# A two-stage graph attention kernel: first block reordered, first groups of a layer built on the layer's own maximum, row additions moved to VectorE

## The chip, the cores and the metric

One Trainium2 chip, one NeuronCore. The metric is the device time of one execution in microseconds. The kernel before took 690.02 us, median of 3 runs (689.08 to 692.15).

## The reference

N = 4096 nodes, 64 channels, an N x N 0/1 adjacency `adj` (int32, 64 MB). Cut to what matters:

```
h = relu(layernorm(x))
x = x + gat(h, slope 0.01, W0) + bias        # layer 0
h = relu(layernorm(x)); h0 = h
for i in 0, 1:                               # layers 1 and 2
    h = 0.2*h0 + 0.8*elu(gat(h, slope 0.2, W[i]))
x = x + concat(h0, h1, h2) @ mlp_w + mlp_b
gat(h): Wh = h @ W;  e = leaky_relu(u_i + v_j)  where adj, else -inf
        softmax over j, then @ Wh
```

## The kernel before

Exp of a leaky ReLU is one of two products of a row factor and a column factor; which one depends on the sign of u_i + v_j. So the attention matrix is never formed. For each sign the kernel multiplies a 0/1 mask by a column-scaled copy of `Wh` (tile `Y`, `Yodd` or `room`, each value split into three bf16 parts: high, mid, low), and scales the rows of the sums (`S`) by `ac`.

A layer is 8 blocks of 512 rows (`pair`, `u`), and a block is 8 groups `g` of 512 columns. For each group:

- ScalarE makes the signs of u + v: 4 instructions (L746); in layers 1 and 2 it makes 3 and VectorE one (`own_signs`, L1141). `signs` has 4 slots, so ScalarE can run four groups ahead.
- VectorE makes the mask of negative sums (`neg_of`, L1312) and that of the others (`positive`, L1292).
- TensorE multiplies both by the group's column copies: 32 matmuls (L511), 256 in a block. A later group of the same block may wait for its column copy too.

In layer 0 the adjacency also comes in: SP issues 64 transfers of 1 MB into four stages, each after the group four before it was converted. VectorE converts most (L935), ScalarE five of 16 (L776); pairs are then joined (L944, L947). Conversions run 9 groups ahead of use.

**Order.** Every engine's order is written by hand; semaphores tie them together. Between two groups VectorE does the work of the block before: `rows(s)` for s = 0 to 8 (sum S, scale, divide, add, layer-norm statistics), then `next_h`. In layer 0 the statistics go to GpSimd, which adds epsilon (L629) and takes the power -1/2 (L631); `next_h` on VectorE then writes `hn` (L1250) for TensorE to turn.

**Column copies.** A copy of group m goes product (VectorE L1023 or GpSimd) to high (ScalarE L762), rest (VectorE L1029), mid (ScalarE L767), low (VectorE L1034 in layer 0, GpSimd L647 after), each step needing the one before. In layer 0 they are built during the first block. For layers 1 and 2, groups 0 to 4 are built a layer ahead on a maximum of their own (`q_of`) and rescaled (L1049) by `factor` once the layer's maximum is known. Groups 5 to 7 (`EARLY` = 5) are built at the turn, share one column maximum and are rescaled too. Groups 0 to 3 (`NEAR` = 4) are multiplied ahead of the turn on a provisional scale; the sums of the first block are then scaled (L1120 on VectorE, L835 on ScalarE) and the copies scaled again (`rescale_again`, L1058) for the blocks after the first.

**The turn into a layer.** VectorE: the maximum over all columns (L1128), group 5 to 7's maximum and three small operations (L1010 to L1013), the exchange over TensorE, the factors, `after_factors`, then `first_of_layer(g)` for g = 5, 6, 7. ScalarE: exps of groups 5 to 7, signs, highs and mids, then the exp of `ac` (L862) and the fetch of the next block's row terms `U` (L729), whose two slots each hold one block. In layer 0 that fetch is issued in the first block at g = 6.

**The start.** Four quarters of x: VectorE's statistics, GpSimd's rstd, then normalising, quarters 0 and 1 on ScalarE (L790), 2 and 3 on VectorE (L982, L984). Attention columns come over TensorE into `rhs` (L1001), which each block's projection needs; they stand behind the fourth quarter's statistics. After the layer's maximum: `convert_and_join(6)`, product of group 0, `convert_and_join(7)`, rest of group 0, product of group 1, then the blocks.

## Time and profile before

| | |
|---|---|
| median of 3 runs | 690.02 us |
| the profiled execution's own time | 692.58 us |
| its span (first to last instruction) | 690.7 us, 1.9 us less |
| mean granted clock of TensorE | 0.973 of full speed |
| TensorE busy | 597.5 us (87%) |
| VectorE busy | 596.1 us (86%) |
| ScalarE busy | 520.6 us (75%) |
| GpSimd busy | 78.3 us (11%) |

Layer 0 runs to about 283 us, layer 1 to about 482 us, layer 2 to the end. A row of the timeline gives the start, the length, the engine, the line, output and input tiles with their sizes and the number of instructions merged; in brackets stands the idle time before it and what ended it.

### The profile page before, as it was taken

Reading aid. Unit: us, or ns where it says so; the run is one execution under the profiler, and the core shown is the slowest. Engines: PE = TensorE matmul, PEld = TensorE weight load, DVE = VectorE, ACT = ScalarE, POOL = GpSimd, SP = SyncE. Lnnn points to the kernel's source line nnn. Section 1 sums busy time; section 2 is a strip of 40 time slices with the busy share of each in tenths; the row PEclk is TensorE's granted clock in tenths of the full one; section 3 lists DMA queues with packets and bytes.
Section 4 is the critical chain, followed back from the end, with each engine's and each line's share of the span. In section 5 each row is a group of like instructions: output and inputs, shape, how many; then the busy total and the mean of one; then the engine's idle time right before and its main releaser. Section 6 shows DMA issues by size and latency. Waiting matters only on the chain.

```text
span 690.7 us, 16459 instructions
## 1 busy us (share of the span) xinstructions
PE 597.5 (87%) x6515; PEld 568.1 (82%) x6515; DVE 596.1 (86%) x1368; ACT 520.6 (75%) x929; POOL 78.3 (11%) x79
## 2 busy tenths in 40 slices
PE   3647779969798878979999999969889999999975
PEld 2546779969787867869999999968879999999965
DVE  5898899999999987899789999988898877887672
ACT  4679889979979997658776788788666767566850
POOL 5000010121413212020011112110010000000000
PEclk9999999999999998999999999999989999999999
DMA  9984798869796500000000000000010000000000
GB/s 315 341 354 174 243 356 306 333 255 355 294 334 258 191 2 17 1 17 17 18 16 2 17 17 17 1 17 1 2 32 1 25 25 24 3 24 24 9 1 17
DMA packets 16200, 76.96 MB, mean 111 GB/s; under 512 B 3002, under 2 KB 4346, under 8 KB 7930
## 3 DMA queue, kind: packets, MB, share of 16 engines
q1 hardware_dynamic: 11776, 69.34, 26.4%
q10 hardware_dynamic: 4346, 6.56, 3.2%
q8 instruction: 52, 0.85, 0.5%
q14 instruction: 26, 0.21, 0.1%
HBM read 74.79 MB, written 1.10 MB: 110 GB/s over the span
## 4 chain that ended last, share of the span: by engine, by line
PE 51%; DVE 23%; ACT 14%; issue 7%; DMA 2%; POOL 2%; ACTq 0%; DVEq 0%; POOLq 0%
PE ps L511 46%; ACT signs L746 11%; PE ps L468 3%; DVE room L1312 3%; DVE room L1292 3%; DVE S L1202 2%; DMA U<-u_rows_dram 2%; ACT oddbits L776 2%; DVE yf L1029 1%; DVE num L1216 1%; PE ps L454 1%; DVE yf L1023 1%; DVE S L1207 1%; POOL small L631 1%; DVE mask L935 1%
## 5 line engine op out<-in xcount | busy, mean ns | idle before, releaser
L746 ACT ACTIVATE signs<-U,vc 128x512 int8<-128x512 f32 x672 | 421.7, 711 | 15.1 <-DMA U<-u_rows_dram 6.4
L511 PE MATMUL ps<-Y,room 128*128 128x195 bf16 x4096 | 377.5, 253 | 50.3 <-DVE room L1292 22.9
L511 PEld LDWEIGHTS ps<-Y,room 128*128 128x128 fp8e4 x4096 | 359.1, 99 | 63.8 <-issue 46.9
L1312 DVE SCALAR_TENSOR_TENSOR room<-mask,signs 128x512 uint32<-128x512 uint32 x182 | 130.5, 717 | 33.2 <-issue 19.6
L1292 DVE SCALAR_TENSOR_TENSOR room<-mask,room 128x512 uint32<-128x512 uint32 x182 | 127.3, 699 | 1.0
L511 PE MATMUL ps<-room 128*128 128x195 bf16 x1024 | 94.0, 250 | 9.2 <-DVE room L1292 4.0
L511 PEld LDWEIGHTS ps<-room 128*128 128x128 fp8e4 x1024 | 88.3, 98 | 12.0 <-issue 6.1
L511 PE MATMUL ps<-Yodd,room 128*128 128x195 bf16 x1024 | 90.4, 247 | 2.3 <-DVE room L1292 2.1
L511 PEld LDWEIGHTS ps<-Yodd,room 128*128 128x128 fp8e4 x1024 | 87.3, 97 | 3.5 <-DVE room L1292 2.5
L1202 DVE TENSOR_REDUCE S<-ps 128x260 f32<-128x780 f32 (+1 forms) x54 | 44.9, 873 | 20.7 <-PE ps L511 20.5
L1141 DVE TENSOR_SCALAR signs<-U,nvc 128x512 uint8<-128x512 f32 x96 | 47.5, 495 | 0.0
L935 DVE TENSOR_SCALAR mask<-room 128x2048 uint8<-128x2048 int32 x32 | 39.4, 1232 | 0.0
L888 ACT ACTIVATE S<-S 128x256 f32<-128x256 f32 (+1 forms) x18 | 7.1, 396 | 40.7 <-DVE S L1223 37.7
L629 POOL TENSOR_SCALAR small<-mv 128x4 f32<-128x4 f32 (+1 forms) x9 | 12.5, 1391 | 210.7 <-DVE mv L1237 210.7
L776 ACT ACTIVATE oddbits<-room,half_one 128x2048 int8<-128x2048 int32 x18 | 35.9, 1992 | 0.0
L767 ACT CAST Y<-yf 128x520 bf16<-128x520 f32 x16 | 10.1, 631 | 33.5 <-DVE yf L1029 33.5
L701 ACT ACTIVATE hT<-ps 128x256 f32<-128x256 f32 (+1 forms) x27 | 9.5, 351 | 30.0 <-PE ps L454 30.0
L657 POOL TENSOR_TENSOR yf<-Wh,bd 128x260 f32<-128x260 f32 x20 | 19.5, 994 | 51.0 <-ACT bd L755 51.0
L454 PE MATMUL ps<-ident,hn 128*128 128x128 f32 x48 | 9.8, 276 | 15.3 <-DVE hn L1250 10.6
L647 POOL TENSOR_TENSOR Y<-yf,Y 128x520 bf16<-128x520 f32 x8 | 10.1, 1261 | 105.2 <-ACT Y L767 105.2
L1216 DVE SCALAR_TENSOR_TENSOR num<-mean,small,num 128x65 f32<-128x65 f32 x96 | 21.2, 281 | 0.2
L454 PEld LDWEIGHTS ps<-ident,hn 128*128 128x128 f32 x48 | 5.4, 140 | 16.9 <-issue 16.9
(133 smaller groups left out, 421.1 us busy)
## 6 DMA issues: line engine op xcount, KB each, us to landing
room<-adj_dram SPq DMA_DIRECT2D x64, 1024.0 KB, 6.9
U<-u_rows_dram ACTq DMA_DIRECT2D x24, 256.0 KB, 3.2
X<-x_dram SPq DMA_DIRECT2D x4, 256.0 KB, 4.3
out_dram<-X SPq DMA_DIRECT2D x7, 128.0 KB, 3.1
out_dram<-X SPq DMA_DIRECT2D x2, 64.0 KB, 1.7
rhs<-mlp_w_dram ACTq DMA_DIRECT2D x2, 48.0 KB, 4.5
rhs<-w_dram SPq DMA_DIRECT2D x2, 48.0 KB, 4.5
signs<-wT_dram ACTq DMA_DIRECT2D x1, 48.0 KB, 3.7
```

Of the source, the lines that this page charges most:

```text
L454: last = pe.transpose(bank(k, 0)[:, i * P:(i + 1) * P], h, ident[:, :])
L468: last = pe.matmul(bank(k, 1 + i % 2)[:, at + cols.start:at + cols.stop], turned_h(layer, pair, u)[c, i // 2 * P:(i // 2 + 1) * P], rhs[c, ...
L511: last = pe.matmul(bank(u, i)[:, k * PARTS * E1:(k + 1) * PARTS * E1], weights(s, which, jj, i), yhat(layer, j, k), start=(j == 0 and k == ...
L657: last = pool.tensor_tensor(yf[:, m % 2, :, k, :], Wh[:, t, :], wide(bd[:, k, t], E1), ALU.mult)
L746: last = act.activation(s8[:, jj * BW:(jj + 1) * BW], urow(layer, pair, u), ACT.Sign, bias=vc[:, layer % 2, j:j + 1])
L776: act.activation(to.bitcast(I8), stage(i % STAGES), ACT.Sign, bias=half_one[:, :], scale=-1.0).then_inc(stage_read_act, 1)
L935: dve.tensor_scalar(to.bitcast(U8), stage(i % STAGES), 0.0, float(BIT[u]), ALU.is_gt, ALU.mult).then_inc(stage_read, 1)
L1141: last = dve.tensor_scalar(s8[:, jj * BW:(jj + 1) * BW], urow(layer, pair, u), nvc[:, layer % 2, j:j + 1], float(BIT[0] | BIT[1]), ALU.is_ ...
L1202: last = dve.tensor_reduce(S[:, t, k, :], ps[:, u, t, k * PARTS * E1:(k + 1) * PARTS * E1].rearrange("p t (q c) -> p t c q", q=PARTS), AX. ...
L1216: last = dve.scalar_tensor_tensor(out=num[:, i, :], in0=mean[:, :], scalar=small[:, 0, i:i + 1], in1=num[:, i, :], op0=ALU.mult, op1=ALU.add)
L1292: dve.scalar_tensor_tensor(out=slot(s, 1), in0=edges(pair, g), scalar=bit, in1=slot(s, 0), op0=ALU.bitwise_and, op1=ALU.bitwise_xor).then_ ...
L1312: dve.scalar_tensor_tensor(out=slot(s, 0), in0=edges(pair, g), scalar=bit, in1=signs[:, g % TSLOTS, :], op0=ALU.bitwise_and, op1=ALU.bitwi ...
```

## The change

1. Start: a one-column activation on ScalarE ahead of the first wait for x; the copy of the attention columns goes between the fourth quarter's statistics and their aggregation.
2. First block of layer 0: `rest(0, 0)`, `product(0, 1)`, the first masks and `low(0)` go ahead of conversion 7; ScalarE's own conversions go behind the group's signs; block 1's `U` is fetched at g = 2.
3. Layer 0's rows: VectorE adds epsilon itself (after a wait for its own statistics), GpSimd only takes the power; `next_h` is two wide tensor-tensor operations instead of four (or two) tensor-scalars; the wait for `ac_ready` moves from s = 0 to s = 1.
4. The turns: groups 5 to 7 use the layer's maximum, so their `q_of` and their three rescales go; two of four second rescales, the row exponents, the exp of `ac` and a store move later; block 1's `U` is fetched before the turn; ScalarE's signs of group 6 are spread around its other steps.

```
-                            if layer:
+                            if layer and g < EARLY:
                                 pe.wait_ge(y_ready, y_scaled(layer, g))
                             else:
-                                pe.wait_ge(y_built, g + 1)
+                                pe.wait_ge(y_built, layer * NG + g + 1)
...
+            act.activation(z[:, 0:1], half_one[:, :], ACT.Identity)
             normalise(0)
...
                     exps(layer, EARLY, EARLY, NG)
-                    group_signs(0, 0, TURN_SIGNS, layer)
+                    group_signs(0, 0, TURN_SIGNS, layer, (0, 1))
                     high(layer, EARLY)
                     high(layer, EARLY + 1)
-                    mid(layer, EARLY)
...
                     last.then_inc(near_scaled, 1)
+                    group_signs(0, 0, TURN_SIGNS, layer, (2,))
+                    mid(layer, EARLY)
+                    group_signs(0, 0, TURN_SIGNS, layer, (3,))
                     mid(layer, EARLY + 1)
...
-                        if at == 0 and AHEAD <= i and by_act(i):
-                            convert(i)
                         if at == 0 and g >= FIRST_SIGNS:
                             group_signs(pair, u, g, layer)
+                            if AHEAD <= i and by_act(i):
+                                convert(i)
                             mid(0, g)
...
-                        if b == 0 and g == (0 if layer else 3):
+                        if (b, g) == ((1, 3) if layer else (0, 3)):
                             act.wait_ge(exps_in, layer + 1)
...
-                        if b < NB - 1 and g == (6 if b == 0 else ACT_FETCH_AT):
+                        if b < NB - 1 and (b or not layer) and g == (2 if b == 0 else ACT_FETCH_AT):
                             fetch(at + 1)
...
                 if layer < 2:
+                    act.wait_ge(act_signs, unit(layer, *LAST, NG - 1) + 1)
+                    fetch((layer + 1) * NB + 1)
...
-            moments(3)
-            dve.wait_ge(prep_psum, 2)
-            dve.tensor_copy(rhs[:, :, C:C + 2], ...)
+            moments(3, take_attention)
...
                 rescale(layer, NEAR)
-                rest(layer, EARLY)
                 dve.wait_ge(bits_used, unit(layer, 0, 0, NEAR - 1) + 1)
...
                 last.then_inc(near_scaled, 1)
+                rest(layer, EARLY)
...
-                if layer:
-                    q_of(layer, EARLY, EARLY, NG)
...
+                dve.tensor_scalar(qln[:, :, EARLY if layer else 0], V[:, :], -1.0, SHIFT * LN2, ALU.mult, ALU.add).then_inc(q_ready, 1)
...
                     convert_and_join(BY_TOP)
                     product(0, 0)
-                    convert_and_join(BY_TOP + 1)
                     rest(0, 0)
...
                         last.then_inc(var_ready, 1)
+                        dve.wait_ge(var_ready, QUARTERS + n + 1)
+                        dve.tensor_scalar(small[:, 2, t], mv[:, t, 1], EPS, None, ALU.add).then_inc(var_raised, 1)
...
-                        for i in range(BT)[t]:
-                            last = dve.tensor_scalar(hn[:, buf(u, half), i, :], tiles(X, pair, u)[:, i, :], mv[:, i, 0:1], small[:, 2, i:i + 1],
-                                                     ALU.subtract, ALU.mult)
+                        h = hn[:, buf(u, half), t, :]
+                        link(dve.tensor_tensor(h, tiles(X, pair, u)[:, t, :], wide(mv[:, t, 0], C), ALU.subtract))
+                        dve.tensor_tensor(h, h, wide(small[:, 2, t], C), ALU.mult).then_inc(h_ready, 1)
...
+                    def first_of_layer():
+
+                        for g in (EARLY, EARLY + 1, EARLY + 2):
+                            neg_of(g)
+                            positive(g)
+                            if g == EARLY:
+                                sum_of_h()
+                                rest(layer, EARLY + 1)
+                                product(layer, EARLY + 2)
+                                take(layer - 1, *LAST, 1)
+                            if g == EARLY + 1:
+                                rest(layer, EARLY + 2)
+                        rescale_again(layer, 0)
+                        rescale_again(layer, 1)
+                        copy_u(layer, 1)
+                        dve.wait_ge(mean_psum, layer + 1)
+                        dve.tensor_copy(mean[:, 0:C], bank(1, 2)[:, 0:C]).then_inc(mean_ready, 1)
+                        row_exponents()
...
                         neg_of(g)
                         between(g, 0)
+                        if start:
+                            low(0)
+                            positive(0)
+                            convert_and_join(BY_TOP + 1)
...
+                        if layer and b == 1 and g + 2 < NEAR:
+                            rescale_again(layer, g + 2)
```

## Rows read from the trace of the kernel before

**Rows 1.** the windows view: busy us (instructions) per engine, TensorE clock, DMA share, GB/s

```profile
84.00:262.00 178.00, 150.16 (x1626) 140.85 (x1624) 169.40 (x377) 164.42 (x264) 36.51 (x29) 0.97 0.69 262
360.00:420.00 60.00, 60.00 (x702) 59.41 (x700) 55.74 (x116) 43.87 (x83) 9.76 (x9) 1.00 0.04 10
```

**Rows 2.** timeline 0 to 30 us: start, length, engine, line, tiles, idle before

```profile
8.70 1.28 ACT L790 ACT_TABLE_LOAD   x1 [8.70 <-DVE small L976]
...
9.99 5.41 ACT L790 ACTIVATE H<-X,small 128x64 f32<-128x64 f32 x16
...
28.19 0.19 DVE L1128 TENSOR_REDUCE top<-vu 128x1 f32<-128x32 f32 x1 [0.24 <-ACT vu L713]
```

**Rows 3.** timeline 30 to 42 us, the first block's start

```profile
30.41 1.22 DVE L935 TENSOR_SCALAR mask<-room 128x2048 uint8<-128x2048 int32 x1
...
31.55 0.76 DVE L1023 TENSOR_TENSOR yf<-Wh,bd 128x260 f32<-128x260 f32 x2
...
33.65 1.23 DVE L935 TENSOR_SCALAR oddbits<-room 128x2048 uint8<-128x2048 int32 x1 [1.34 <-DMA room<-adj_dram]
...
35.40 0.69 DVE L1029 TENSOR_TENSOR yf<-yf,Y 128x520 f32<-128x520 f32 x1
...
37.84 2.55 ACT L746 ACTIVATE signs<-U,vc 128x512 int8<-128x512 f32 x4
...
41.53 0.68 DVE L1312 SCALAR_TENSOR_TENSOR room<-mask,signs 128x512 uint32<-128x512 uint32 x1
41.64 0.64 ACT L767 CAST Y<-yf 128x520 bf16<-128x520 f32 x1 [1.25 <-DVE yf L1029]
```

**Rows 4.** a group of ScalarE, 39 to 75 us: busy, mean ns, idle before

```profile
L767 ACT CAST Y<-yf 128x520 bf16<-128x520 f32 x7 | 4.4, 628 | 4.7 <-DVE yf L1029 4.7
```

**Rows 5.** chain of waits, 60 to 80 us: start, length, what

```profile
66.82 7.55 DMA U<-u_rows_dram
```

**Rows 6.** timeline, where the second block of layer 0 begins

```profile
72.26 0.64 ACT L767 CAST Y<-yf 128x520 bf16<-128x520 f32 x1 [0.87 <-DVE yf L1029]
...
74.49 3.78 ACT L746 ACTIVATE signs<-U,vc 128x512 int8<-128x512 f32 x6 [1.60 <-DMA U<-u_rows_dram]
75.09 0.22 DVE L1368 COPY mean<-ps 128x64 f32<-128x64 f32 x1
77.14 0.69 DVE L1312 SCALAR_TENSOR_TENSOR room<-mask,signs 128x512 uint32<-128x512 uint32 x1 [1.83 <-issue]
```

**Rows 7.** timeline around the rows' square root, fourth block of layer 0

```profile
146.99 2.82 POOL L629 TENSOR_SCALAR small<-mv 128x4 f32<-128x4 f32 x1 [18.05 <-DVE mv L1237]
...
148.50 1.22 DVE L935 TENSOR_SCALAR mask<-room 128x2048 uint8<-128x2048 int32 x1
...
149.89 1.04 POOL L631 TENSOR_TENSOR small<-small,minus_half 128x4 f32<-128x4 f32 x1
...
151.04 1.72 DVE L1250 TENSOR_SCALAR hn<-X,mv,small 128x64 f32<-128x64 f32 x4 [1.31 <-POOL small L631]
```

**Rows 8.** the same place in the seventh block

```profile
234.69 2.22 POOL L631 TENSOR_TENSOR small<-small,minus_half 128x4 f32<-128x4 f32 x1
```

**Rows 9.** VectorE's group, 84 to 262 us

```profile
L1250 DVE TENSOR_SCALAR hn<-X,mv,small 128x64 f32<-128x64 f32 x25 | 9.7, 448 | 6.0 <-POOL small L631 5.7
```

**Rows 10.** timeline of the turn into layer 2

```profile
494.00 1.45 DVE L1023 TENSOR_TENSOR yf<-Wh,bd 128x260 f32<-128x260 f32 x4 [0.21 <-DVE factor L1066]
...
497.70 1.44 DVE L1312 SCALAR_TENSOR_TENSOR room<-mask,signs 128x512 uint32<-128x512 uint32 x1
...
501.44 2.55 ACT L746 ACTIVATE signs<-U,vc 128x512 int8<-128x512 f32 x4
...
506.33 0.75 DVE L1049 TENSOR_SCALAR Y<-Y,factor 128x780 bf16<-128x780 bf16 x2
...
520.51 0.69 DVE L1292 SCALAR_TENSOR_TENSOR room<-mask,room 128x512 uint32<-128x512 uint32 x1
```

**Rows 11.** chain of waits after it

```profile
512.25 18.22 PE ps L511 x192
```

More of the change, by code:

```diff
@@ L324, in y_scaled @@
         def y_scaled(layer, m):
-            return (layer - 1) * NG + m + 1
+            return (layer - 1) * EARLY + m + 1
         def before(pair, u):
@@ L676, in row_rstd @@
                 def row_rstd(pair, u, half=None):
-                    rstd(QUARTERS + nth(pair, u, half), small[:, 2, tt(half)], mv[:, tt(half), 1])
+                    rstd(QUARTERS + nth(pair, u, half), small[:, 2, tt(half)])
                 if layer == 2:
@@ L864, in signs_of @@
                             convert(i)
-                        if b == 0 and layer and g == 7:
+                        if b == 1 and layer and g == 2:
                             store_u(layer, 1)
@@ L968, in moments @@
                 link(last)
+                if within:
+                    within()
                 for i in t:
@@ L1151, in _ @@
                 link(dve.tensor_scalar(Q[:, 1:2], spread_bank(layer)[:, 0:1], alpha / LN2, MAGIC, ALU.mult, ALU.add))
+                link(dve.tensor_scalar(V[:, :], Q[:, :], MAGIC, LN2, ALU.subtract, ALU.mult))
+                dve.tensor_scalar(qln[:, :, EARLY if layer else 0], V[:, :], -1.0, SHIFT * LN2, ALU.mult, ALU.add).then_inc(q_ready, 1)
                 if layer:
[L1153 to L1154 removed]
+                    factors(layer, Q, slice(0, EARLY + 1))
                     after_factors(layer)
                 else:
[L1157 to L1158 removed]
                     convert_and_join(BY_TOP)
                     product(0, 0)
[L1161 removed]
                     rest(0, 0)
@@ L1199, in rows @@
                             dve.wait_ge(bits_used, unit(layer, pair, u, NG - 1) + 1)
-                        dve.wait_ge(ac_ready, layer + 1)
                         for k in range(2):
@@ L1205, in rows @@
                     elif s == 1:
+                        dve.wait_ge(ac_ready, layer + 1)
                         ac4 = tiles(ac[:, :, :].rearrange("p k t -> p t k"), pair, u)[:, t, :]
@@ L1338, in bits @@
-                    for g in range(NG):
-                        if layer and b == 0:
-                            if g >= TURN_MASKS:
-                                first_of_layer(g)
-                            continue
-                        G = unit(layer, pair, u, g)
+                    def first_of_layer():
[15 more added lines that the diff above has]
+                        row_exponents()
@@ L1344, in bits @@
+                    if layer and b == 0:
+                        first_of_layer()
+                        return
+                    for g in range(NG):
+                        start = at == 0 and g == 0
                         neg_of(g)
                         between(g, 0)
+                        if start:
+                            low(0)
+                            positive(0)
+                            convert_and_join(BY_TOP + 1)
                         if b == 0 and g == 2:
@@ L1355, in bits @@
                         between(g, 1)
-                        positive(g)
+                        if not start:
+                            positive(g)
                         if at == 0:
-                            low(g)
-                            if g == 0:
+                            if g:
+                                low(g)
+                            else:
                                 convert_and_join(AHEAD - 1)
```

58 lines of the change are left out of this document (18 added, 40 removed).

## The prediction, made before the changed kernel was run

> **What bounds the kernel now.** I read the page first, then the windows by stage, then the chain of waits, then the timeline where the chain crosses edited lines. Layers 1 and 2 are TensorE's: in 360 to 420 us it is busy in all 60.00 us, VectorE in 55.74 [rows 1]. Nothing the change does inside those blocks can pay. Layer 0 is different: in 84 to 262 us VectorE is busy 169.40 of 178.00, ScalarE 164.42, TensorE 150.16 [rows 1]. Two engines are nearly full there and wait for each other; DMA moves 262 GB/s at a share of 0.69, so it has room. Three stretches are bound by nothing but order: the start, the first block, and the two turns. That is where the edits lie, so the prediction is a sum over these places. A delay taken from the start or from a block of layer 0 is kept to the end, since no engine there waits for a fixed time, the adjacency stream apart.
>
> **Start.** ScalarE loads its table at 8.70, for 1.28 us, when the first quarter is already there, and normalises until 15.40 [rows 2]. The new activation loads it while ScalarE still waits for x (8.70 us of idle), so it costs nothing, and ScalarE's part comes 1.3 us earlier. The attention copy, moved in front of one aggregation, lets TensorE's first projections follow ScalarE. The maximum over the columns, at 28.19 [rows 2], hangs on that chain and on VectorE's conversions, which hang on arrival: conversion 7 waits 1.34 us for its transfer [rows 3]. The transfers are nearly back to back here, so I take 0.9 of the 1.3 us at the first product (31.55 becomes 30.6), bounds 0 and 1.3. If conversion 6 finds its data late, 0.9 goes.
>
> **First block.** Today product 0 is ready at 32.31, and its rest comes at 35.40 behind the late conversion 7 [rows 3]. A row of 1.22 us followed directly has the next start 1.14 later (30.41 to 31.55 [rows 3]), so I count each length less 0.08. New order: product 30.6 to 31.35, high on ScalarE 0.6, rest 32.1, product of group 1 32.75, first mask 33.5, low 34.15 (mid is done at 33.9), second mask 34.75, conversion 7 at 35.4. Behind it: two conversions of 1.14, two joins of 0.6, product 0.68, rest 0.61, which is 4.8, so the mask of group 1 starts at 40.2 against 41.53 [rows 3]. The wait of 1.34 is gone, but 0.75 of it comes back as a wait for high. ScalarE's signs of group 1 start 2.44 us behind the start of rest 0 today (35.40 to 37.84 [rows 3]); two signs of group 0 now stand ahead of mid 0, so I put them at 35.0, 2.9 earlier. But its mid of group 1 waits for the rest at 40.2: it starts at 40.3, not 41.64 [rows 3].
>
> From mid 1 to the end of mid 7, ScalarE takes 31.3 us today (41.64 [rows 3] to 72.90 [rows 6]). Of that it waits: 4.7 us in all for rests, less the 1.25 in front of mid 1 [rows 3, 4], which leaves 3.4, so 27.8 us is its own work. With its conversions behind the signs, VectorE gets the signs a conversion sooner in three groups of seven and has the rest ready before ScalarE asks; counted through with the lengths above, one wait of 0.35 survives. Mid 7 ends at 40.3 + 27.8 + 0.4 = 68.5. Today the second block's signs then wait for the row terms, issued at 66.82 and 7.55 us under way [rows 5], and start at 74.49 [rows 6]. Issued four groups earlier, some 20 us, they are there, even at twice that length. So ScalarE is 6.0 us earlier. VectorE's own end of the block moves from 75.3 [rows 6] to 71.1 in the same count, 4.2 earlier, and its first mask of the second block, which waited until 77.14 [rows 6] for signs, starts at 71.1, 6.0 earlier. Term: **-6.0**, the start's 0.9 in it. Bounds: -4.2 (VectorE's end alone decides) and -6.4 (the surviving wait goes too).
>
> **Rows of layer 0.** GpSimd's add takes 2.82 us at 146.99 and ends 0.09 after VectorE's conversion (148.50 + 1.22 = 149.72); the power then takes 1.04, and VectorE stands idle 1.31 before it writes `hn` [rows 7]. Such waits are 5.7 us in five of the seven blocks [rows 9]. In the seventh block the add gets through and the power takes 2.22 instead, again to just behind a conversion, and there is no wait [rows 8]. So a GpSimd operation here is held until VectorE pauses, and removing the add removes 0.09 + 0.08, not 2.82, wherever the power is held in its place. If it is held in the same four blocks, they keep 1.31 - 0.17 = 1.14 each, and the seven waits fall from 5.7 to 4.6. Against that VectorE takes over seven adds of four columns; no row has this one, the nearest small rows are 0.19 and 0.22 [rows 2, 6], and with its wait for VectorE's own statistics I take 0.26: 1.8 us. `hn` costs 9.7 us for 25 instructions [rows 9], 1.55 for a block's four, and 1.72 where GpSimd works beside it [rows 7]. One wide operation of 520 elements is 0.69 [rows 3], so one of 256 is about 0.4, and two with a link 0.9, or 1.5 beside GpSimd: about 0.15 less a block, 1.0 in seven. Together 1.1 + 1.0 - 1.8 = +0.3 gained. Term: **-0.4**, as the one short wait in the last block goes as well. Bounds: +1.8 (adds only, nothing gained) and -4.9 (all 5.7 and the 1.0 gained, less 1.8). ScalarE could follow: it has 13.6 us idle there [rows 1].
>
> The Trainium skill (SBUF — State Buffer, "Who interferes with whom") says that GpSimd and a VectorE instruction in a two-port mode exclude each other for a whole instruction, and that two SBUF inputs on VectorE contend with GpSimd's reads. The ends 0.09 us behind a conversion agree. By this rule the new wide subtraction, with two SBUF inputs, would gain nothing beside GpSimd; I count 0.2 a block for it.
>
> **Turns.** Take the second; the first has the same rows within 0.2 us. VectorE works almost without a pause from 494.00 to the second mask of the third group of the second block, at 520.51 to 521.20 [rows 10]. TensorE's chain of six groups from 512.25 is 18.22 us for 192 matmuls [rows 11]; at the pace of 360 to 420 us (702 matmuls in 60.00 us [rows 1]) 192 take 16.4, the rest is these waits, and from there TensorE stands no more. So the price of a turn is VectorE's time up to that mask. Off: three rescales of 0.75, 0.67 each when packed, 2.0. The removed `q_of` lay in the wait for TensorE's exchange and gives nothing; `qln` now stands ahead of the exps, so product 5 starts 0.2 later. New wait: rest 7 needs high 7, which ScalarE makes after mid 6 (rest 6 ends at 501.2) and signs of 2.55 [rows 10], so at 501.2 + 0.7 + 2.5 + 0.6 = 505.0; VectorE is there at 504.0: 1.0. GpSimd's three lows go on stretching a VectorE instruction each (a mask of 1.44 instead of 0.69 at 497.70 [rows 10]). The deferred second rescales, the row exponents and the last `take` are moved inside the stretch: nothing. Net 2.0 - 0.2 - 1.0 = 0.8 a turn, so **-1.6** for both. TensorE will be seen starting the second block 2 us earlier and then standing for 1.7 us before its third group. Bounds for both: -3.6 (no wait, no shift) and +1.0 (the wait at high 7 becomes 2.5). Fetching the next `U` ahead of the turn removes a wait on ScalarE of some 2.4 us that VectorE hardly saw.
>
> **Sum.** -6.0 - 0.4 - 1.6 = -8.0 us. The profiled execution took 692.58, 1.9 more than its span of 690.7, so it should come at 684.6 with a span of 682.7. It lies 2.56 above the median; from the median of 690.02 the prediction is **682.0 us**.
>
> **Rivals.** (a) *GpSimd isn't held.* With one operation left, the power goes through as in the seventh block [rows 8] everywhere, and VectorE's 5.7 us go [rows 9]. For: three blocks of seven do it now. Against: four don't, at the same spacing. Some 3 to 4.5 us more: 678. The skill's rule, first come first served for a whole instruction, is what decides between this and the sum, and it leaves the case open. (b) *The turns and the rows give nothing*, their new waits eating the rescales: -4.2 to -5.5, so 685. For: the stall at high 7 is already half of the gain. (c) *The first block's gain is given back to the adjacency stream.* If VectorE, 6 us ahead, waits for transfers as at 33.65 [rows 3], the first block keeps only 2 us: 688. Against: a share of 0.69 later [rows 1]. (d) *Slower:* at a turn TensorE's idle stretches before the second and third groups of the second block let its clock fall from the 2.4 to the 1.2 GHz level. A group of 32 matmuls is 3.0 us at full clock (18.22 / 6 [rows 11]), so at half of it up to 3.0 more. It decides if it lasts: three such groups over both turns eat the 8 us, and from four on the kernel is over 0.5% slower, 694. Against: the clock column reads 1.00 in 360 to 420 us, though the turn before it has TensorE idle too [rows 1].
>
> **How the numbers follow.** Chances: the sum 0.50 (its own range 680 to 685), (a) 0.18, (b) 0.17, (c) 0.11, (d) 0.04. The bounds added up are -14.9 (675.1) and -1.4 (688.6); with two in ten left out I take 677 to 687. A measurement here tells about 0.5%, 3.5 us: faster holds the sum, (a), (b): 0.85; same is (c): 0.11; slower (d): 0.04.
>
> **What would show it.** Table load before 8 us; first product near 30.6; second block's signs near 68.5 with no wait for `U`; in layer 0 the power some 2.2 to 3.8 us long where it was 1.04, and `hn` still idle about 1.1 before it in four blocks; at a turn, rest 7 with an idle of 1 us for ScalarE, and the third group of the second block 0.8 earlier against product 5. Wrong if the second block starts less than 4 us earlier, if VectorE starts to wait for transfers, or if a turn is longer than before.

## The result, and the profile after

| | before | changed |
|---|---|---|
| median | 689.93 us (689.08 to 692.15, 4 runs) | 682.75 us (682.13 to 684.71, 4 runs) |
| the profiled execution's own time | 692.58 us | 684.71 us |
| its span | 690.7 us | 682.9 us |
| TensorE's mean granted clock | 0.973 | 0.983 |

The ratio is 0.9896, 95% interval 0.9865 to 0.9927: the change makes the kernel 1.0% faster, 7.2 us. The prediction was 682.0 us in a range of 677 to 687, and for the profiled execution 684.6 us with a span of 682.7. The total came as forecast. The parts did not: no gain of the start can be measured, and the turns gave more than their term of 1.6 us (3.1 in the profile, 2.2 by time).

The windows view of the changed kernel answers to [rows 1] (busy us and instructions of TensorE, its weight loads, VectorE, ScalarE, GpSimd, then clock, DMA share, GB/s):

```profile
84.00:262.00 178.00, 147.92 (x1633) 139.25 (x1634) 171.81 (x374) 165.81 (x266) 31.24 (x22) 0.99 0.68 261
360.00:420.00 60.00, 60.00 (x700) 59.11 (x698) 57.11 (x121) 43.47 (x86) 11.57 (x11) 1.00 0.03 11
```

The blocks of layers 1 and 2 are as they were, TensorE busy in all 60.00 us. In layer 0 VectorE has more work (171.81 against 169.40) and GpSimd less.

One event at each border, the same in both traces, shows where the time went. All times are in us from the span's start; "mask" is VectorE's first mask of the second block of layer 0, and a turn runs from VectorE's product of group 5 to the first of TensorE's row-turning matmuls (L454) in the second block of the new layer.

| | before | changed | kept so far |
|---|---|---|---|
| maximum over the columns | 28.19 | 29.41 | +1.2 |
| first product | 31.55 | 32.77 | +1.2 |
| mask | 77.14 | 74.59 | -2.6 |
| product at turn 1 | 294.23 | 289.60 | -4.6 |
| end of turn 1 | 329.53 | 323.66 | -5.9 |
| product at turn 2 | 494.00 | 488.37 | -5.6 |
| end of turn 2 | 530.30 | 522.42 | -7.9 |
| span | 690.7 | 682.9 | -7.8 |

**The start** of the changed kernel, timeline (start, length, engine, line, tiles, idle before it and what ended it), answers to [rows 2, 3]:

```profile
4.33 1.28 ACT L804 ACT_TABLE_LOAD   x1 [4.33 <-issue]
...
8.69 2.76 ACT L792 ACTIVATE H<-X,small 128x64 f32<-128x64 f32 x8 [2.87 <-DVE small L985]
9.49 0.47 DVE L1001 TENSOR_SCALAR signs<-ones,linb_sb 32x128 f32<-32x128 f32 x2 [0.84 <-DMA bias_sb<-bias_dram]
...
11.57 0.13 DVE L985 SCALAR_TENSOR_TENSOR small<-small 128x8 f32<-128x8 f32 x1
...
11.74 2.76 ACT L792 ACTIVATE H<-X,small 128x64 f32<-128x64 f32 x8 [0.30 <-DVE small L985]
...
18.41 0.50 ACTq L725 DMA_DIRECT2D u_rows_dram<-urows  x1
...
24.49 0.36 ACTq L731 DMA_DIRECT2D U<-u_rows_dram  x1
24.98 0.38 ACT L703 ACTIVATE mask<-ps 128x256 f32<-128x256 f32 x1 [3.26 <-DMA u_rows_dram<-urows]
27.18 1.23 DVE L942 TENSOR_SCALAR oddbits<-room 128x2048 uint8<-128x2048 int32 x1 [1.10 <-DMA room<-adj_dram]
29.41 0.19 DVE L1140 TENSOR_REDUCE top<-vu 128x1 f32<-128x32 f32 x1 [0.40 <-ACT vu L715]
```

The table is loaded while ScalarE waits anyway, and its normalising starts at 8.69, 1.3 us earlier than in [rows 2]. The lead is then lost: the second quarter's normalising has to wait for its shift (0.30), ScalarE stands 3.26 us for the first store of the row terms, which its own fetch waits for, VectorE stands 1.10 us for a conversion's transfer, and the maximum comes 1.2 us late. The second block's first mask comes 2.6 us earlier in this profile: the prediction had named "less than 4 us earlier" and VectorE waiting for transfers as signs of being wrong; the first is met here, and the second in part (1.10 us, where the kernel before had one wait of 1.34 [rows 3]). The repeats below have 4.5 and 4.3 us.

**The second block of layer 0**, timeline, answers to [rows 6]:

```profile
71.41 0.64 ACT L769 CAST Y<-yf 128x520 bf16<-128x520 f32 x1 [0.29 <-DVE yf L1041]
...
71.95 5.61 ACT L748 ACTIVATE signs<-U,vc 128x512 int8<-128x512 f32 x9
...
74.59 0.69 DVE L1321 SCALAR_TENSOR_TENSOR room<-mask,signs 128x512 uint32<-128x512 uint32 x1
```

The wait for `U` of 1.60 us and VectorE's idle of 1.83 are gone. From the first product to the mask it is 41.8 us instead of 45.6.

**The rows of layer 0**, GpSimd's timeline from 84 to 262 us; the five powers of the last blocks all take 1.28 us, one is shown. This answers to [rows 7, 8]:

```profile
91.54 2.19 POOL L633 TENSOR_TENSOR small<-small,minus_half 128x4 f32<-128x4 f32 x1 [74.44 <-DVE small L1248]
116.36 2.19 POOL L633 TENSOR_TENSOR small<-small,minus_half 128x4 f32<-128x4 f32 x1 [22.62 <-DVE small L1248]
...
143.69 1.28 POOL L633 TENSOR_TENSOR small<-small,minus_half 128x4 f32<-128x4 f32 x1 [18.84 <-DVE small L1248]
```

VectorE's waits in the same stretch (what waited for what: us in total, times, longest), whole; `hn` isn't among them any more, and in [rows 9] it had 5.7 us:

```profile
DVE room L1321 <- ACT signs L748: 2.6, 5, 1.2
DVE room L1321 <- issue: 0.9, 2, 0.6
```

VectorE's groups there (busy us, mean ns, idle before), new work of the rows:

```profile
L1260 DVE TENSOR_TENSOR hn<-X,mv 128x256 f32<-128x256 f32 x7 | 6.7, 958 | 0.3
L1261 DVE TENSOR_TENSOR hn<-hn,small 128x256 f32<-128x256 f32 x7 | 3.8, 541 | 0.2
...
L1248 DVE TENSOR_SCALAR small<-mv 128x4 f32<-128x4 f32 x7 | 1.2, 170 | 0.2
```

**The turn into layer 2**, timeline, answers to [rows 10, 11]:

```profile
488.37 1.45 DVE L1035 TENSOR_TENSOR yf<-Wh,bd 128x260 f32<-128x260 f32 x4 [0.21 <-ACT bd L757]
...
491.81 2.90 PE L511 MATMUL ps<-Y,room 128*128 128x195 bf16 x32 [1.35 <-DVE ps L1131]
...
494.73 2.90 PE L511 MATMUL ps<-Y,room 128*128 128x195 bf16 x32
...
496.07 1.63 DVE L1321 SCALAR_TENSOR_TENSOR room<-mask,signs 128x512 uint32<-128x512 uint32 x1
...
498.95 0.70 DVE L1041 TENSOR_TENSOR yf<-yf,Y 128x520 f32<-128x520 f32 x1 [0.53 <-ACT Y L764]
...
507.08 5.64 PE L511 MATMUL ps<-Y,room 128*128 128x195 bf16 x64 [2.07 <-DVE room L1301]
...
513.38 0.68 DVE L1301 SCALAR_TENSOR_TENSOR room<-mask,room 128x512 uint32<-128x512 uint32 x1
...
514.21 1.96 PE L511 MATMUL ps<-Y,room 128*128 128x195 bf16 x21 [1.49 <-DVE room L1301]
```

The three rescales are gone. VectorE is at the second mask of the third group of the second block 25.01 us after product 5 (513.38 - 488.37), where it took 26.51 (520.51 - 494.00 [rows 10]). TensorE starts the second block early, stands 2.07 us before it and 1.49 us before its third group. The one new wait of VectorE, rest 7 for high 7, is 0.53 us.

### The profile page after: what moved, and what is told of

Same layout as the page of the kernel before. It is cut to its first block, busy times and chain, and to the rows that moved or that the text cites. A ratio compares the mean times of both kernels' runs of the same rounds, so it can differ in the third digit from the quotient of the medians.

```text
span 682.9 us, 16438 instructions
## 1 busy us (share of the span) xinstructions
PE 590.2 (86%) x6515; PEld 562.9 (82%) x6515; DVE 594.0 (87%) x1345; ACT 520.2 (76%) x930; POOL 72.7 (11%) x70
## 4 chain that ended last, share of the span: by engine, by line
PE 48%; ACT 20%; DVE 19%; issue 8%; DMA 3%; SPq 1%; POOL 0%; ACTq 0%; DVEq 0%; POOLq 0%
PE ps L511 45%; ACT signs L748 16%; ACT oddbits L778 2%; PE ps L468 2%; DVE room L1321 2%; DVE room L1301 2%; DVE yf L1041 2%; DVE S L1209 1%; DMA U<-u_rows_dram 1%; DVE mask L942 1%; DVE num L1224 1%; DMA u_rows_dram<-urows 1%; DVE X L1236 1%; DVE yf L1035 1%; DVE S L1215 1%
## 5 line engine op out<-in xcount | busy, mean ns | idle before, releaser
L511 PE MATMUL ps<-Y,room 128*128 128x195 bf16 x4096 | 370.4, 250 | 52.1 <-DVE room L1301 38.4
L511 PEld LDWEIGHTS ps<-Y,room 128*128 128x128 fp8e4 x4096 | 353.7, 98 | 64.2 <-issue 47.8
L511 PE MATMUL ps<-room 128*128 128x195 bf16 x1024 | 92.4, 247 | 6.7 <-DVE room L1301 4.0
L511 PE MATMUL ps<-Yodd,room 128*128 128x195 bf16 x1024 | 91.9, 250 | 4.0 <-DVE room L1301 4.0
L511 PEld LDWEIGHTS ps<-Yodd,room 128*128 128x128 fp8e4 x1024 | 88.7, 98 | 5.4 <-DVE room L1301 2.5
L633 POOL TENSOR_TENSOR small<-small,minus_half 128x4 f32<-128x4 f32 (+2 forms) x13 | 19.2, 1479 | 206.7 <-DVE small L1248 205.9
L649 POOL TENSOR_TENSOR Y<-yf,Y 128x520 bf16<-128x520 f32 x8 | 10.4, 1299 | 103.0 <-ACT Y L769 103.0
L468 PE MATMUL ps<-rhs,hT 64*128 64x130 f32 (+1 forms) x192 | 17.8, 299 | 3.7 <-ACT hT L703 3.7
L468 PEld LDWEIGHTS ps<-rhs,hT 64*128 64x128 f32 x192 | 13.0, 188 | 8.6 <-ACT hT L703 5.6
```

The costliest lines, as they stand in the source:

```text
L468: last = pe.matmul(bank(k, 1 + i % 2)[:, at + cols.start:at + cols.stop], turned_h(layer, pair, u)[c, i // 2 * P:(i // 2 + 1) * P], rhs[c, ...
L511: last = pe.matmul(bank(u, i)[:, k * PARTS * E1:(k + 1) * PARTS * E1], weights(s, which, jj, i), yhat(layer, j, k), start=(j == 0 and k == ...
L633: pool.tensor_tensor(to, to, minus_half[:, 0:to.shape[1]], ALU.pow).then_inc(rstd_ready, 1)
```

## The experiments

Below are twelve runs of ten kernels, in three groups, each with times of the kernel before beside it. "Part" is the numbering of the change above. "Product to mask" is the first block as in the table above; before it is 45.59 us.

**The same kernel again.** No edit.

> The changed kernel once more, for a second profile. In its first profile ScalarE stood 3.26 us because the store of the first row terms (issued at 18.41) was not done until 24.45, and the maximum over the columns came at 29.41. Theory A (the store stands behind a stream of adjacency transfers that now has no gap when it is issued): the wait comes again, over 2 us, maximum at 28.5 to 29.5. Theory B (that one transfer was slow by chance in this execution): the wait is mostly under 1 us and the maximum comes at about 27.3. Under B the whole is 2 us shorter than 684.7 in this execution.

683.5 us beside 689.14 before. The store is issued at 19.31 and ScalarE doesn't wait for it, so the 3.26 us are not a fixed cost of the change. But the start isn't early either: the maximum comes at 28.62. Timeline of this run:

```profile
8.71 2.76 ACT L792 ACTIVATE H<-X,small 128x64 f32<-128x64 f32 x8 [2.86 <-DVE small L985]
10.37 0.47 DVE L1001 TENSOR_SCALAR signs<-ones,linb_sb 32x128 f32<-32x128 f32 x2 [1.70 <-DMA bias_sb<-bias_dram]
...
12.63 2.76 ACT L792 ACTIVATE H<-X,small 128x64 f32<-128x64 f32 x8 [1.17 <-DVE small L985]
...
28.62 0.18 DVE L1140 TENSOR_REDUCE top<-vu 128x1 f32<-128x32 f32 x1
```

Here is a step that was overlooked. VectorE waits for the last small parameter (`bias_sb`) before it reaches the third quarter's statistics, and the second quarter's shift, which ScalarE needs, stands behind them. The later these parameters land (8.84 to 10.37 us in the first six of these profiles), the more of ScalarE's lead is gone: 1.17 us of idle here, 0.30 in the first profile. And the maximum doesn't wait for ScalarE in this profile (28.62, no idle before it): VectorE's own work behind the same wait for the parameters sets it. More on that below. The first block from product to mask takes 40.66 us.

**Without the early table load.**

```
-            act.activation(z[:, 0:1], half_one[:, :], ACT.Identity)
```

> The changed kernel without the early one-column activation, so the table is loaded at 8.7 us again; all else as changed. Theory A: conversion 0 and with it the fifth transfer and the store come about 1 us later; if the gap in the stream opens again, the store lands within 3 us, ScalarE does not wait, and the maximum comes at 28 to 28.5, earlier than the 29.41 of the changed kernel: the early load was worth nothing or less. Theory B (chance): the maximum comes 1 us later than in an undisturbed execution with the load, about 28.3, and the whole is 0.5 to 1 us longer than that.

682.58 us once, with the maximum at 28.12, 0.5 us before that of the repeat with the load (the prediction would have it later), and timed again, beside the changed kernel:

> The changed kernel without the one-column activation, timed in five rounds. The prediction's term: 0.9 us slower. Theory B above, the start isn't set by ScalarE: within 0.3 us of the changed kernel. A third way, the earlier stores and fetch of the row terms meet the adjacency stream and sometimes take 6 and 9 us: without the early load slightly faster, by up to 1 us.

683.23 us (682.02 to 684.11), ratio to before 0.9897 [0.9879, 0.9914]. The changed kernel in the same group, with this expectation:

> The changed kernel once more, timed in five rounds, as the base of this group. From 0.9896 [0.9865, 0.9927] I expect a ratio of 0.989 to 0.991 to the kernel before. If the parts simply add (first block with fetch -4.0 to -5.2, turns -2.3, rows -0.3, start 0) it is -6.6 to -7.8 us, 0.9887 to 0.9904. If they add to more than their sum, because the order of the first block pays only with the earlier start, it is below 0.988.

683.25 us (682.45 to 683.6), ratio 0.9896 [0.9882, 0.9911]. The early load is worth 0.0 us, with an uncertainty of over 1 us from the two intervals. The profile of the changed kernel in this group has the first product at 30.87, the earliest of all and near the 30.6 of the prediction, and still a wait for the store:

```profile
18.22 0.50 ACTq L725 DMA_DIRECT2D u_rows_dram<-urows  x1
...
22.20 0.36 ACTq L731 DMA_DIRECT2D U<-u_rows_dram  x1
22.70 0.38 ACT L703 ACTIVATE mask<-ps 128x256 f32<-128x256 f32 x1 [1.16 <-DMA u_rows_dram<-urows]
...
27.54 0.18 DVE L1140 TENSOR_REDUCE top<-vu 128x1 f32<-128x32 f32 x1
```

In the profile without the early load in the same group the store is issued at 19.60 and the fetch at 22.41, with no wait. So 1.38 us of lead at the store are 0.21 at the fetch: here the store's landing sets the fetch's place. The maximum, though, hangs on neither: 27.54 has no idle before it.

**More room for the store.** SP's fifth adjacency transfer waits until the store has landed.

```
+                if i == STAGES:
+                    sp.wait_ge(u_stored, 16)
```

> The changed kernel, with SP's fifth adjacency transfer held until the store of the first row terms has landed, so that the store meets an empty stream. Theory A: the store lands within 2.5 us of its issue, ScalarE's wait for it is under 0.5 us, the maximum over the columns comes by 27.5 or when its conversions allow. The transfers behind it all come some 3 us later, so conversions wait and the whole need not gain (680 to 686). Theory B: the wait for the store is as in the plain changed kernel, whatever that is in its second profile, since the stream had nothing to do with it.

685.64 us. The fetch goes out at 21.55 with no wait, but a conversion waits 3.57 us for its transfer and the maximum comes at 31.72. From product to mask it is 40.66. Holding the stream back costs what it delays; the adjacency stream has no room at the start. That the stream was what slowed the store isn't shown by this run: in the changed kernel without part 3 (below) the store also goes out at 18.74, the stream isn't held, and ScalarE doesn't wait for it either.

**The start alone** (part 1 on the kernel before).

```
+            act.activation(z[:, 0:1], half_one[:, :], ACT.Identity)
             normalise(0)
...
-            moments(3)
+            moments(3, take_attention)
```

> The kernel before with only the start changed: the early table load, and the attention columns copied ahead of the fourth aggregation. Theory A: ScalarE is 0.9 to 1.3 us earlier at the first turned block (14.0 to 14.4 instead of 15.30), but the store then waits in the packed stream and the maximum is not earlier than 28.19; the whole is within 1 us of the kernel before or up to 2 us longer. Theory B: the maximum comes at about 27.3 and the whole is 0.5 to 1 us shorter.

690.13 us beside 689.14, one time each: no gain seen. Parameters landed late (VectorE's operation at 10.37), the maximum came at 30.15 behind a conversion that waited 1.44 us for its transfer.

**The first block alone** (part 2, with its fetch).

```
                     convert_and_join(BY_TOP)
                     product(0, 0)
-                    convert_and_join(BY_TOP + 1)
                     rest(0, 0)
...
+                        if start:
+                            low(0)
+                            positive(0)
+                            convert_and_join(BY_TOP + 1)
```

> The kernel before with only the first block changed: conversion 7 behind the first masks, ScalarE's conversions behind the signs, block 1's row terms fetched at g = 2. The prediction's terms without the start's 0.9: 5.1 us less. Theory F (the traces: from product 0 to the first mask of the second block 45.6 us before, 41.8, 40.7, 40.7 and 40.7 us in the four profiles with the new order): 4 to 5 us less, about 685.3; the low end if the row terms' transfer again lands late at the start.

686.5 us (683.67 to 687.19, 6 runs), ratio 0.9924 [0.9904, 0.9944]: -5.2 us. Product to mask 40.66. This is the largest part. (The edit shows two of its places; ScalarE's conversions and the fetch are moved as in the change.)

**The fetch alone:** block 1's `U` at g = 2 of the first block.

```
-                        if b < NB - 1 and g == (6 if b == 0 else ACT_FETCH_AT):
+                        if b < NB - 1 and g == ((6 if layer else 2) if b == 0 else ACT_FETCH_AT):
```

> The kernel before with one digit changed: in the first block of layer 0 the next row terms are fetched at g = 2 instead of g = 6. Theory F1 (only ScalarE's wait of 1.60 us for the transfer goes; the rest of the first block's gain is the order of conversions): the second block's signs start at 72.9 instead of 74.5 and the kernel is 1.6 us faster at most, 688.3. Theory F2 (the chain's 7.55 us of transfer are the stretch that counts): about 4 to 5 us less, and the order of conversions is worth nothing.

690.1 us (12 runs), ratio 0.9984 [0.9969, 0.9999]: -1.1 us. The second block's signs start at 72.68 with no wait for `U`; product to mask is 43.25, so of the first block's 4.9 us in the profiles the fetch is 2.3 and the order 2.6. By time the fetch alone is less, 0.1 to 2.1 us.

**The rows alone** (part 3; the move of the wait for `ac_ready` stays with part 4 here and in the next kernel).

```
+                        dve.tensor_scalar(small[:, 2, t], mv[:, t, 1], EPS, None, ALU.add).then_inc(var_raised, 1)
...
+                        link(dve.tensor_tensor(h, tiles(X, pair, u)[:, t, :], wide(mv[:, t, 0], C), ALU.subtract))
+                        dve.tensor_tensor(h, h, wide(small[:, 2, t], C), ALU.mult).then_inc(h_ready, 1)
```

> The kernel before with only the rows of layer 0 changed: epsilon added by VectorE, the power alone on GpSimd, next_h as two wide operations. The prediction's term: 0.4 us less, whether GpSimd is held or not decides up to 4.9. Theory C (chance hold): in the kernel before the add is held in some executions and not in others (4 of 7 blocks in its profile, 0 of 7 in the profile with only the start changed), with the add gone the power is never held; the mean gain is small, 0 to 1.5 us, and the spread of the times gets smaller. In its profile: every power at 1.28 or 2.19 us, none followed by a wait for hn; 215 us from the first mask of the second block to product 5 of the first turn, where the kernel before had 217.1 with four holds and 213.5 with none. Theory H (the wide operations and the removed waits both pay): 2 us less in every execution.

690.45 us (12 runs), ratio 0.9995 [0.9982, 1.0009]: -0.3 us, within its uncertainty nothing. `hn` waited for nothing in the profile.

**The changed kernel without part 3.**

```
-                    rstd(QUARTERS + nth(pair, u, half), small[:, 2, tt(half)])
+                    rstd(QUARTERS + nth(pair, u, half), small[:, 2, tt(half)], mv[:, tt(half), 1])
```

> The changed kernel with the rows of layer 0 as before (epsilon on GpSimd, narrow hn). Theory A, the hold of GpSimd's add is a matter of chance, one to four blocks of seven, and about as dear as VectorE's adds: within 1 us of the changed kernel, and the profile shows GpSimd's add at 2.2 to 2.8 us in one to four blocks with an idle of about 1.3 before hn in each. Theory B, the adds on VectorE are a pure cost, because the hold is rarer than the execution first profiled had it: 1 to 1.8 us faster. Theory C, the prediction's: 0.4 us slower; up to 4 slower if all seven are held.

683.7 us (683.32 to 684.23), 0.45 above the changed kernel of the group, ratio 0.9907 [0.9891, 0.9924]; the two intervals overlap, so this too is within its uncertainty nothing. GpSimd's timeline of the second and third of its blocks:

```profile
113.51 2.21 POOL L629 TENSOR_SCALAR small<-mv 128x4 f32<-128x4 f32 x1 [22.53 <-DVE mv L1243]
115.81 1.04 POOL L631 TENSOR_TENSOR small<-small,minus_half 128x4 f32<-128x4 f32 x1
...
141.90 2.82 POOL L629 TENSOR_SCALAR small<-mv 128x4 f32<-128x4 f32 x1 [18.65 <-DVE mv L1243]
144.80 1.04 POOL L631 TENSOR_TENSOR small<-small,minus_half 128x4 f32<-128x4 f32 x1
```

The add was held (over 2.2 us) in two of seven blocks and took 0.47 in the other five. Over the profiles that have it, it was held in:

| kernel | held | `hn` waits, us | mask to turn 1, us |
|---|---|---|---|
| before | 4 of 7 | 5.7 | 217.1 |
| start alone | 0 | 0.6 | 213.5 |
| turns alone | 2 | 3.2 | 216.6 |
| first block alone | 1 | 1.9 | 214.6 |
| fetch alone | 3 | 5.7 | 217.2 |
| changed without part 3 | 2 | 3.0 | 215.6 |
| the eight profiles with part 3 | (no add) | 0 | 214.8 to 215.4 |

Those eight are of five kernels, the changed one three times among them.

**The turns alone** (part 4).

```
-                if layer:
-                    q_of(layer, EARLY, EARLY, NG)
...
-                        rescale(layer, g)
```

> The kernel before with only the two turns changed. The prediction's own term (VectorE's time from product 5 to the mask of the third group, 0.8 us a turn): 1.6 us less than before, 688.3 against 689.9. Theory T, from the two traces (product 5 to TensorE's turning in the second block: 35.3 becomes 34.1 at the first turn, 36.3 becomes 34.1 at the second, as groups at the lower clock no longer stand in TensorE's way there; 0.2 lost before product 5): 3.1 us less, about 686.8, clearly faster.

688.13 us (12 runs), ratio 0.9968 [0.9954, 0.9981]: -2.2 us, between 1.3 and 3.2. Turn 1 took 33.93 us and turn 2 34.05.

**A shift moved.** The step found in the second profile, taken out: one instruction of VectorE goes ahead of the third quarter's statistics.

```
-            moments(2)
             shift(1)
+            moments(2)
```

> The changed kernel with one instruction moved: VectorE writes the second quarter's shift straight behind its wait for the parameters, ahead of the third quarter's statistics. Theory A, the landing of the parameters took the gain of the early table load: the second quarter's normalising starts at about 11.45 us, straight behind the first's, even where the parameters land late, the first turned block is out at about 14.2, and the first product comes 0.3 to 0.9 us earlier than in the same execution state of the changed kernel, so 682.4 to 681.8 where that has 682.7. Theory B, the maximum over the columns hangs on VectorE's conversions and their transfers whatever ScalarE does: normalising at 11.45 as well, but the maximum stays at 28.1 to 28.7 and the time doesn't move by 0.3 us.

```profile
8.64 5.41 ACT L792 ACTIVATE H<-X,small 128x64 f32<-128x64 f32 x16 [2.79 <-DVE small L985]
9.71 0.47 DVE L1001 TENSOR_SCALAR signs<-ones,linb_sb 32x128 f32<-32x128 f32 x2 [1.11 <-DMA bias_sb<-bias_dram]
10.51 0.17 DVE L985 SCALAR_TENSOR_TENSOR small<-small 128x8 f32<-128x8 f32 x1 [0.33 <-POOL small L633]
...
26.99 0.17 ACT L715 COPY vu<-ps 128x8 f32<-128x8 f32 x1 [0.34 <-PE ps L468]
...
27.37 0.68 DVE L954 TENSOR_TENSOR mask<-mask,oddbits 128x512 uint32<-128x512 uint32 x1
27.98 0.18 DVE L1140 TENSOR_REDUCE top<-vu 128x1 f32<-128x32 f32 x1
```

ScalarE normalises both quarters in one stretch of 5.41 us though the parameters come late (the wait is 1.11). 682.39 us (682.01 to 683.0), ratio 0.9886 [0.9872, 0.9901]. It has the lowest median of all and beats the one before by 1.1%; against the changed kernel's 683.25 it is 0.86 us, which these intervals don't settle, and the profile shows no gain where one was expected. The store is waited for again, 1.00 us, and still ScalarE's last `vu` is there at 26.99 + 0.17, while VectorE joins a conversion until it takes the maximum at 27.98. That is the expectation's theory B: ScalarE is early and the maximum stays. The first product, 31.31, is later than the 30.87 of the changed kernel in the same group, whose parameters landed 0.4 us earlier.

## Why the total was right and the parts were not

**The start: the step that failed.** The prediction took 0.9 us at the first product ("31.55 becomes 30.6"). Measured in three profiles of the changed kernel: 32.77, 31.95 and 30.87; with the shift moved 31.31, without part 3 31.40, with more room for the store 35.06, with the start alone 33.49. The seven profiles without the early load have 31.48 to 32.13. The load itself was foreseen rightly, 1.3 us earlier, in idle time. What it runs into was not. The prediction hung the maximum on ScalarE's chain and on transfers, and left out how long VectorE's own chain is, from the end of its wait for the small parameters through two quarters and six conversions to the maximum. The profiles show both chains:

| what the maximum hangs on | profiles | its length |
|---|---|---|
| VectorE's chain: operation behind the wait for `bias_sb` to the maximum | 5 (the repeat, the changed kernel again, without part 3, shift moved, fetch alone) | 18.24 to 18.27 us |
| ScalarE's chain: first turned block to the maximum | 6 (all but one of those without the early load) | 12.87 to 12.89 us |
| a late transfer or the late store on top | 3 (first profile, more room for the store, start alone) | |

The parameters let VectorE go on at 8.84 to 10.50 us, so its chain puts the maximum at 27.1 to 28.8 (worked out from these rows). ScalarE's chain with a late load has it at 28.1 to 28.5. So the early load can gain only where the parameters land early. Where they did, in the last group, it gained 0.97 us at the first product (30.87 against 31.84 without it) and kept 0.17 at the mask (72.86 against 73.03): `U` was fetched at 22.20 and 22.41 and came about 9.4 us later in both, and ScalarE waited for it 1.39 and 0.59. The store's landing ahead of the fetch is a second matter: it held ScalarE up for 3.26, 1.16 and 1.00 us with the early load, but for 0.81 us too in the kernel with the rows alone, which has no early load and issues the store at 19.39. It decided the maximum only in the first profile. The move of the attention copy was not run by itself; VectorE's chain is 18.24 us without it (fetch alone) and 18.25 with it. The prediction named only the transfers ("if conversion 6 finds its data late, 0.9 goes").

**The first block: right in its mechanism, mis-sized with the start.** The count gave 40.5 us from product to mask (30.6 to 71.1). The first block alone has 40.66, and so have the second profile and the one with more room for the store. Of the nine profiles with the new order six have 40.65 to 40.68. The first profile has 41.82 and the changed kernel's last 41.99, and both had ScalarE waiting for the first block's own `U`, 1.20 and 1.39 us, because the fetch that is issued at 22 to 24 us takes about 9; without the early load it is 41.19 with a wait of 0.59. With the start, the term was -6.0; the first profile kept 2.6, the two repeats 4.5 and 4.3, and by time the part is -5.2 with an interval from -6.6 to -3.9. Fetching `U` early took its wait away, as counted, and the adjacency stream took nothing back in the block (rival c): behind the first product VectorE waits for no transfer in any of the nine, and the part alone has one wait of 0.59 us at conversion 6, ahead of the product. By the prediction's own terms rival (c) would have been 686.0 (690.02 - 2.0 - 0.4 - 1.6), not 688.

**Rows: right in the sum, wrong in the reason.** The term was -0.4; measured -0.3 alone and -0.45 in place. But the prediction held that the power would be held in place of the add and that `hn` would go on waiting for 4.6 us. It is held, twice 2.19 us, but `hn` never waited: VectorE's add starts 0.4 us behind the start of the aggregation (143.34 behind 142.94), the power at 143.69 ends at 144.97, and `hn` is due at 146.37. So the waits went as in rival (a), but that didn't give its 3 to 4.5 us, for two reasons. First, the 5.7 us of [rows 9] were one execution's: other profiles with the same rows have 0.6 to 5.7, and their time over the seven blocks goes with it, 213.5 to 217.2. The prediction took as a rule what changes from one execution to the next. Second, the adds cost about 1.4 us (1.2 busy and 0.2 idle; 1.8 was counted), and the wide `hn` saves nothing: it takes 6.7 + 3.8 = 10.5 us in seven blocks. The prediction had 1.55 a block, from 25 instructions of 9.7 us in a trace that lacks three of the 28; the four profiles that have all 28 narrow ones show 10.0 to 10.4. Against an execution with nothing held, the new rows are 1.5 us dearer (215.0 to 213.5); against the one profiled first, 2.1 cheaper.

The wide subtraction shows why. Timeline of the second and fourth blocks, changed kernel:

```profile
93.84 0.43 DVE L1260 TENSOR_TENSOR hn<-X,mv 128x256 f32<-128x256 f32 x1
...
145.46 1.99 POOL L649 TENSOR_TENSOR Yodd<-yf,Yodd 128x520 bf16<-128x520 f32 x1 [0.49 <-ACT Yodd L769]
146.37 1.36 DVE L1260 TENSOR_TENSOR hn<-X,mv 128x256 f32<-128x256 f32 x1
147.77 0.43 DVE L1261 TENSOR_TENSOR hn<-hn,small 128x256 f32<-128x256 f32 x1
```

The subtraction takes 0.43 us where GpSimd does nothing, and 1.36 beside GpSimd's low (1.35 to 1.36 in four of the seven blocks, 0.42 to 0.43 in the other three). The Trainium skill (SBUF — State Buffer, "Who interferes with whom") says that a VectorE instruction with two SBUF inputs contends with a GpSimd instruction that reads SBUF. By that rule the trace agrees: 1.36 us against 0.43 for the same line.

**The turns: the wait mis-sized, and one gain not seen.** The prediction had 0.8 a turn: 2.0 of rescales off, 0.2 for `qln`, 1.0 for the wait at high 7. The product did move by 0.2 (2.88 to 3.08 us behind the maximum), and the rescales were worth 2.0. But the wait was 0.53, as ScalarE made the signs of group 6 in time, so VectorE gained 1.5 from product to mask. That is turn 2; at turn 1 it gained 1.23 (26.25 to 25.02), and the whole turn as much (35.30 to 34.06). But turn 2 as a whole gained 2.25 (36.30 to 34.05), and the rest is TensorE's. Its rows in the kernel before, turn 1 and then turn 2:

```profile
307.48 4.52 PE L511 MATMUL ps<-room 128*128 128x195 bf16 x32 [2.32 <-DVE room L1049]
312.49 2.90 PE L511 MATMUL ps<-room 128*128 128x195 bf16 x32 [0.49 <-DVE room L1049]
...
498.46 4.38 PE L511 MATMUL ps<-Y,room 128*128 128x195 bf16 x32 [2.17 <-ACT ps L835]
...
512.25 18.22 PE L511 MATMUL ps<-Y,room 128*128 128x195 bf16 x192 [2.12 <-DVE Y L1049]
```

In the windows view of the same kernel the clock is 0.57 in the first of these stretches and 0.67 in the stretch behind 512.25:

```profile
308.00:312.00 4.00, 4.00 (x28) 3.37 (x26) 3.97 (x9) 1.63 (x4) 1.25 (x1) 0.57 0.19 67
...
514.00:518.00 4.00, 4.00 (x34) 3.78 (x33) 3.82 (x8) 4.00 (x8) 0.00 (x0) 0.67 0.26 66
```

Behind idles of 2.32 and 2.17 us a group of 32 matmuls ran partly at the 1.2 GHz level and took 4.52 and 4.38 us instead of 2.90. At turn 1 this hit group 6, and the idle before group 7 took it up (0.49 left). At turn 2 it hit the group at 498.46, which the next idle of 1.21 us took up, and then, behind 2.12 us of idle, group 7 at 512.25. Behind that one TensorE doesn't stand again before its row-turning matmuls: 192 matmuls took 18.22 us, where 64 at full clock take 5.64, so 1.3 us too long, and the turn ended 0.8 to 1 us late. The prediction read this 18.22 [rows 11] as waits and work. With part 3 alone, and with the first block alone, the slow group was group 7 at turn 1 (4.52 us), and that turn too took 36.35 and 36.29. The new order has 1.49 us of idle before the third group: in the kernel with the turns alone the clock fell again (0.64 in 513 to 517 us), and its turn 2 still took 34.05. The same is seen at turn 1 of the changed kernel: 128 matmuls took 12.76 us, and the turn 34.06. Rival (d) looked for the clock in the new turn, but it was in the old one: there it cost 0.8 to 1 us, and the new turn has the slack to hide it. Both turns together were -3.1 in the profile with the 0.4 of the product's move, -2.2 by time.

**Sum.** By time the parts are -5.2 (first block with fetch), -2.2 (turns), -0.3 (rows) and 0 (start), -7.7 together; the whole is -7.2, and by the tighter interval -6.1 to -8.1. The prediction's -6.0, -1.6, -0.4 make -8.0. So the right total is in part luck: a start counted too high by 0.9 and turns counted too low by 0.6 cancel in part. In the rows two errors cancel as well: all the waits for `hn` went, where the prediction kept 4.6 us of them, and the saving of 1.0 for the wide `hn` wasn't there, beside waits that in most profiles were smaller than the 5.7 it started from.

## What to carry to other kernels

Before a step at the start is counted as gained, measure every chain that ends at the same place, from its own first wait: here VectorE's chain from the landing of the parameters, 18.25 us in the five profiles where it decided, took what the early table load and the moved shift gave ScalarE. Take no wait from one profile for a constant: a helper engine's small operation was held in none to four of seven blocks, with the same instructions. And a stretch in which a chain "stands no more" can still hold its own slow group; compare each group's length with the full-clock one before the other engine is called the bound.

## What was not expected of the hardware

- A small GpSimd operation (128 x 4) took 0.47 us or 2.2 to 2.8 us with the same instructions around it; which blocks it hit changed from one profile to the next.
- From the issue of a 2 KB store to DRAM beside the adjacency stream to the fetch that waited for it, 3.6 to 6.1 us passed in the four profiles with such a wait. A 256 KB broadcast fetch of `U` took 7.1 to 9.4 us there, against 3.0 at the first turn of the kernel before.
- TensorE ran a group at the lower clock after an idle of 2.07 to 2.33 us in some turns and not in others: at turn 2 of the changed kernel, after 2.07 us of idle, 64 matmuls took 5.64 us at a clock of 1.00; at its turn 1, after 2.08 us, 128 took 12.76 us, with a clock of 0.57 in 308 to 312 us.
